# Two fp16 casts from GpSimd to ScalarE, one subtraction from GpSimd to VectorE, and a later start of hq's first half

### What does this kernel compute?

```python
def attention(x):                        # 16 heads of 8
    g = x @ Wg.T + bg;  v = x @ Wv.T + bv
    corr = (g_i . g_j) / (|g_i| |g_j| + 1e-8)
    corr = (corr * m + 1) / 2            # m: causal, 128 back
    denom = mean_j(corr) + 0.5
    fit = 1 / (denom * sum_i(1 / denom))
    P = softmax(corr * fit, masked)
    return (P @ v) @ Wo.T + bo

def ffn(x):                              # fp4_linear rounds both operands
    h = silu(fp4_linear(x, w_gate)) * fp4_linear(x, w_up)
    return fp4_linear(h, w_down)

x = layernorm(x + attention(x))
out = layernorm(x + ffn(x))
```

### What was edited?

GpSimd's two casts to fp16 (`B16` and `A16`, high pieces) become activations with Copy on ScalarE: B's behind the second tanh of batch t-3, ahead of exponential pair 1, and A's behind `values_out(t - 1, 1)`, ahead of exponential pair 2. A's low piece moves from GpSimd to VectorE, ahead of h's rounding. On GpSimd, `h_times_scale(x, 0)` waits until both halves of h are rounded, where it waited for its own half (the last three batches keep the old wait).

```diff
             def h_times_scale(x, k):
-                pool.wait_ge(s_hr, 2 * (NT * x + k) + 2)
+                pool.wait_ge(s_hr, 2 * (NT * x + (k if x >= B - 3 else 1)) + 2)
...
 # GpSimd's loop
-                if live(t + 1):
-                    pool.wait_ge(s_fit, 8 * (t + 1) + 8)
-                    need(pool, s_B, 32 * (t + 1))
-                    pool.tensor_copy(B16[:, :, 0:3:2, :], twice(Bf)).then_inc(s_Bhi, 1)
...
-                if live(t + 2):
-                    pool.wait_ge(s_gh, t + 3)
-                    need(pool, s_A, 32 * (t + 2))
-                    pool.tensor_copy(A16[:, :, 0:2, :], twice(gh)).then_inc(s_Ahi, 1)
...
-                if live(t + 2):
-                    pool.wait_ge(s_Ahi, t + 3)
-                    pool.tensor_tensor(A16[:, :, 2:4, :], twice(gh), A16[:, :, 0:2, :], ALU.subtract).then_inc(s_Alo, 1)
...
 # ScalarE's loop
                 if live(t - 3):
                     tanh(t - 3, 1)
+                if live(t + 1):
+                    act.wait_ge(s_fit, 8 * (t + 1) + 8)
+                    need(act, s_B, 32 * (t + 1))
+                    act.activation(B16[:, :, 0:3:2, :], twice(Bf), ACT.Copy).then_inc(s_Bhi, 1)
                 if t > 0:
                     exps(t, 1)
                 if live(t - 1):
                     values_out(t - 1, 1)
+                if live(t + 2):
+                    act.wait_ge(s_gh, t + 3)
+                    need(act, s_A, 32 * (t + 2))
+                    act.activation(A16[:, :, 0:2, :], twice(gh), ACT.Copy).then_inc(s_Ahi, 1)
                 exps(t, 2)
...
 # VectorE's loop, ahead of round_h
+                if live(t + 2):
+                    dve.wait_ge(s_Ahi, t + 3)
+                    dve.tensor_tensor(A16[:, :, 2:4, :], twice(gh), A16[:, :, 0:2, :], ALU.subtract).then_inc(s_Alo, 1)
```

### What did one profiled run look like?

How to read it: one execution, slowest core, us unless ns; L and a number is a source line. 1 busy time by engine, 2 the same in 40 slices (tenths; PEclk the granted TensorE clock), 3 DMA queues, 4 the chain that set the end, 5 groups by cost and what they waited for, 6 DMA issues and landing times. The chain is left out here.

```text
span 341.4 us, 12986 instructions
## 1 busy us (share of the span) xinstructions
PE 267.0 (78%) x5012; PEld 177.4 (52%) x5012; DVE 257.5 (75%) x729; ACT 214.5 (63%) x515; POOL 203.3 (60%) x473
## 2 busy tenths in 40 slices
PE   5506788879698989899999989898989989633731
PEld 4303446545466656656666565656656655513531
DVE  3724468667879998989898989898989878854631
ACT  2112454657668687888878787888788877450331
POOL 7471652616565778786869696878773453442441
PEclk9999999989899999999999999999999989995765
DMA  4123021312121323141405132332323010010000
GB/s 117 29 49 79 18 63 33 64 33 65 34 62 35 66 34 88 24 97 24 107 17 94 35 81 34 79 78 36 63 36 78 20 35 17 1 31 0 17 15 18
DMA packets 47235, 16.27 MB, mean 48 GB/s; under 512 B 35842, under 2 KB 47172, under 8 KB 47172
## 3 DMA queue, kind: packets, MB, share of 16 engines
q1 hardware_dynamic: 47172, 15.43, 21.4%
HBM read 4.93 MB, written 2.10 MB: 21 GB/s over the span
## 5 line engine op out<-in xcount | busy, mean ns | idle before, releaser
L603 ACT ACTIVATE Pm<-S 128x384 f32<-128x384 f32 x256 | 111.5, 489 | 47.1 <-PE S L794 46.8
L815 PE MATMUL OT<-Pm,gv 128*32 128x256 f32 (+1 forms) x1024 | 59.7, 354 | 0.0
L788 PE MATMUL S<-BT,AT 32*32 32x160 f16 (+4 forms) x2048 | 41.1, 225 | 14.0 <-ACT Pm L603 7.5
L518 POOL TENSOR_TENSOR hq<-hm,hs 128x352 f32<-128x352 f32 x32 | 28.2, 882 | 26.6 <-DVE hm L1231 26.6
L788 PEld LDWEIGHTS S<-BT,AT 32*32 32x32 f16 x2048 | 17.8, 88 | 48.0 <-ACT Pm L603 31.0
L815 PEld LDWEIGHTS OT<-Pm,gv 128*32 128x32 f32 x1024 | 28.1, 115 | 21.7 <-issue 7.3
L936 PE MATMUL WD<-wdT,hqT 128*128 128x128 f32 (+1 forms) x192 | 28.9, 307 | 11.1 <-ACT hqT L672 11.1
L936 PEld LDWEIGHTS WD<-wdT,hqT 128*128 128x128 f32 (+1 forms) x192 | 25.8, 213 | 13.6 <-ACT hqT L672 13.4
L794 PE MATMUL S<-mask,ident 32*32 32x96 f16 x1024 | 31.4, 208 | 0.0
L846 PE MATMUL WC<-wguT,xaT 128*128 128x352 f32 x58 | 25.6, 524 | 6.9 <-ACT xaT L699 6.4
L512 POOL TENSOR_TENSOR hn<-h,hrn 128x352 f32<-128x352 f32 x32 | 25.2, 809 | 1.3
(11 more groups left out here) (158 smaller groups left out, 638.5 us busy)
## 6 DMA issues: line engine op xcount, KB each, us to landing
xT<-x_turned_dram SPq DMA_DIRECT2D x16, 128.0 KB, 2.4
x_res<-x_dram SPq DMA_DIRECT2D x16, 128.0 KB, 2.6
out_dram<-yo SPq DMA_DIRECT2D x16, 128.0 KB, 2.4
AT<-A SPq DMA_TRANSPOSE x32, 2.5
BT<-B SPq DMA_TRANSPOSE x32, 2.5
wf<-w_down_dram SPq DMA_DIRECT2D x1, 176.0 KB, 2.4
wgv<-wgv_dram SPq DMA_DIRECT2D x1, 128.0 KB
wf<-w_gate_dram SPq DMA_DIRECT2D x1, 128.0 KB, 2.3
```

The costliest lines, as they stand in the source:

```text
L518: pool.tensor_tensor(b3(hq[:, k, 0:I]), b3(hm[:, k]), bc(hs[:, k], QB), ALU.mult).then_inc(s_hq, 1)
L603: act.activation(Pm[:, group % PR, hd % 4, :], S[:, (H * x + hd) % 3, 0:SCW], ACT.Exp, scale=1.0 / ZS).then_inc(s_exp, 1)
L788: pe.matmul(S[k0:k0 + KG, bank, at:at + n], AT[r:r + 32, x % 2, c, q:q + KG], BT[r:r + 32, x % 2, c, q:q + n], start=(kt == 0), stop=False)
L815: i = pe.matmul(OT[VP * g:VP * (g + 1), T - (q1 - q0):T], gv_flat[:, at:at + VP], Pm[:, (GROUPS * x + c) % PR, g, q0:q1], start=(kt == 0 a ...
```

### How fast was the old version?

| | |
|---|---|
| median of 3 runs | 343.06 us (341.67 to 344.02) |
| the profiled execution | 343.5 us, span 341.4 us |
| TensorE's mean granted clock | 0.943 |

### What was predicted before the run?

Chains crossing engines were taken to close the period of about 16 us a batch, no engine having much to give. 343.1 + 1.4 (+0.1 us over 14 batches) + 2.3 (start) gave about 346.8 us, between 340.5 and 352.

### Faster or slower?

New time over old: 1.032, so slower.

The changed kernel takes 353.53 us (median of 10 runs, 352.39 to 355.0) against 343.04 us before (10 runs). The ratio is 1.032, 95% interval 1.030 to 1.035. Now and then a run falls into a slower state of the chip (349.89 us for the kernel before); ratios leave such runs out. The profiled execution has a span of 351.0 us, where it was 341.4 us.

What follows compares the result with a forecast made beforehand.

Steps and rivals of the forecast that it cites:

- The stall in step 0: Step 0, ScalarE: A's cast waits for gh of batch 2 ahead of exponential pair 2; four pairs slide about 5 us.
- The give-back: Steps -1 and 0, TensorE: A's low piece comes sooner, which gives back 2 to 3 us.
- the net of the start: Start of the kernel: the exponentials' slide less what the sooner low piece gives back, counted as +2.3 us.
- ScalarE's casts in the steady step: Each batch, ScalarE: two casts of about 0.59 us fall mostly into its waits, leaving perhaps 0.15 us between exponentials.
- B's cast off the chain to rstd, and hq later: Each batch, GpSimd: chain loses B's 0.61 us cast, Newton starts about 0.5 us later; wins perhaps 0.2 us.
- VectorE's sum: Each batch, VectorE: adds A's low piece, about 0.68 us, loses 0.48 us of rounding stretch under hq; +0.2 us.
- The strongest way to the other side: Rounding's stretch and B's cast lie on the period's loop, ScalarE's casts fit its waits: 0.4 us gained per batch, about 339.5 us.

### Why was the prediction right in direction and wrong in size?

The main cause of the slowdown is ScalarE's two casts, and they cost their time in the start. With both casts put back on GpSimd alone the kernel took 342.99 us, level with the kernel before (1.001, 1.000 to 1.003), where the changed one takes 353.53 us. What is left of the change then is two effects that cancel: A's low piece on VectorE makes each steady step about 0.4 us longer, and the start is 3.6 us shorter.

The parts depend on each other. With the casts on ScalarE, A's low piece on VectorE doesn't shorten the start: put back on GpSimd alone, it left gh of batch 7 (its genes divided by their norms) at 124.07 us, where it is 124.15 us in the changed kernel, and the kernel took 349.15 us. So by that order the low piece costs 4.4 us, all behind the start, and the casts on ScalarE with the later start of hq (the last multiplication of h's rounding, on GpSimd) cost the other 6.1 us, all in the start. In either order the casts are the larger part. The prediction added up 3.7 us for the whole; it was 10.5 us.

**The stall in step 0.** The prediction said that A's cast on ScalarE would wait for gh of batch 2 ahead of exponential pair 2, and that the pairs behind it would slide by about 5 us. They slid by 5.5 us (33.84 to 39.37 us), and TensorE waited 8.11 us. With that cast moved behind pair 5 in step 0 alone the kernel took 351.2 us, 2.3 us less, and gh of batch 7 came 3.2 us sooner. So this step was right, but it is only some 2 to 3 of the 10.5 us.

**The give-back, and the net of the start: the step that failed.** The prediction counted 2 to 3 us back from the sooner low piece and a start longer by 2.3 us. At gh of batch 3 the changed kernel was 2.6 us behind, as said. But the lag then grew to 7.15 us at batch 7, and the prediction had stopped at step 0. Two things were missed.

First, B's cast also has a place in a queue. In the start it stands behind ScalarE's squares of the next genes: Bf of batch 1 (its genes times the fitness, B's cast's input) was ready at 29.04 us and cast at 32.14 us. VectorE waited 3.76 us for it, and the norms of batch 2 hang on VectorE. With the casts on GpSimd gh of batch 2 began at 35.99 us instead of 38.37 us. Some 1.5 of these 2.4 us are this queue, as the squares themselves were only 0.9 us later (31.38 against 30.45 us). Together they ate what the sooner low piece had won, 2.5 us against the kernel before: the give-back was of the size forecast, and the casts on ScalarE took it away.

Second, steps 1 to 5 have not yet the shape of the steady step. In step 1 A's cast stood ahead of exponential pair 2 again, waiting for the DMA that turns the A before it, and TensorE waited 2.04 us. With ScalarE's casts only from step 1 on, the start was still 6.9 us longer than with none and the kernel took 348.58 us, against 342.99 us with none. With them only up to step 0 the start was 7.2 us longer in the profiled run, the longest of four, and the kernel took 346.92 us. So both parts of the start carry a cost; their sizes are known only to a few us. In step 3 of the changed kernel the first layer norm's output (y1) came 17.9 us after the y1 before it, against 15.3 us with the casts on GpSimd. In that step it took 2.61 us instead of 1.42 us from TensorE's turning of `xm`, x's last multiplication, to the squares of the genes, while the granted clock showed 0.79 for the 8 us around it, a mix of the levels 2.4 and 1.2 GHz; ahead of it TensorE had been busy only 4.19 of 8 us. The Trainium skill's "TensorE: Matmul & The Clock Gate", Part 1 (What's actually happening), says that the array's clock is gated to half by default and that activity releases it. The fall to 0.79 behind the emptier stretch agrees with that; the 0.51 from 94 to 102 us came behind 8 us with TensorE busy for 6.17, so emptiness alone doesn't tell where it falls. How the lag of steps 1 to 5 splits between ScalarE's queue and this clock stays open.

**ScalarE's casts in the steady step.** The prediction left 0.15 us a step for them, beyond ScalarE's waits. The step is 16.49 us with them and 16.50 us with both on GpSimd, A's low piece being on VectorE in both, so it is nothing. They cost ScalarE 0.63 us each, and fit into waits: the layer norm's rstd now ends before ScalarE comes to y1, which no longer waits for it.

**B's cast off the chain to rstd, and hq later.** The prediction gave this pair of moves a gain of 0.2 us a step. Rstd does come earlier, but y1 then stands in ScalarE's own queue, so that part bought nothing. What hq's late start brings in the changed kernel comes on VectorE: with its old wait put back alone the kernel took 355.17 us and the step 16.67 us, 0.2 us more. Nor did Newton start 0.5 us later for it, as forecast: from `xm` to its first instruction it was 5.08 us with the old wait and 4.94 us with the new.

**VectorE's sum: the second term that was mis-sized.** The prediction took 0.68 us for A's low piece less 0.48 us for the rounding that hq had stretched, +0.2 us. Both lengths were right (0.68 us; 0.99 to 0.52 us). But hq stretches what runs under it, and it had only been moved: it now lies on the second instruction of Newton's seed, 0.50 us instead of 0.17 us. From `xm` to `rden`, the operand of TensorE's fitness sum, VectorE's stretch grew from 4.59 to 4.99 us, and that sum, behind which the projection and the next scores stand, waits 0.47 us for `rden` where it waited for nothing. With A's low piece back on GpSimd alone the stretch was 4.41 us, the wait was gone, the step 16.09 us (16.06 before), and the kernel 349.15 us. So hq's move and the casts made the stretch 0.18 us shorter and not 0.48, and A's low piece added 0.58 us. The step grew by 0.4 us, against the +0.1 us forecast. The Trainium skill's "SBUF — State Buffer", section Who interferes with whom, says that a VectorE instruction with two SBUF inputs contends with a GpSimd instruction that reads SBUF, that one in a two-port mode contends with GpSimd too, and that the one that comes second is blocked. The trace agrees for the rounding, which has two inputs and takes 0.99 us under hq and 0.52 us otherwise; the reductions keep their length of 0.41 us under hq. The seed's instruction has one input and is stretched as well, and no row shows in which mode it ran, so the reason for its stretch is open.

**The strongest way to the other side**, a gain of 0.4 us a step, did not come. It rested on the rounding's stretch and B's cast both being on the loop that sets the period, and on ScalarE's casts fitting into its waits. The last held. VectorE's stretch is on the loop in the changed kernel (4.99 and 5.17 us go with steps of 16.49 and 16.67 us), but with A's low piece on GpSimd the shorter one, 4.41 instead of 4.59 us, left the step at 16.09 us where it was 16.06 us.

### What carries over to other kernels?

An instruction that waits holds everything behind it in its engine's queue. So when work moves to another engine, ask of every step of the pipeline's start, not only of the steady one, whether its input is there when its turn comes, and follow the lag until the steady step is reached: a pair of casts that the steady step hides altogether cost some 10 us here.

Moving an engine's work away from an instruction that it slows doesn't remove the slowing, it moves it too. Look at what lies under the new place, and add it to the sum: the seed's 0.33 us took back most of the rounding's 0.47 us.

Two effects that cancel look like none. The kernel with the casts back on GpSimd timed level with the one before, yet its steady step was 0.4 us longer and its start 3.6 us shorter; a table of when each batch begins shows both.

### What did the runs show of the hardware?

- A small VectorE instruction of 0.17 us (128 x 32) took 0.50 us when it met GpSimd's multiplication of 128 x 352, and a rounding of 0.52 us took 0.99 us. They lost 0.33 and 0.47 us, so the short one lost the greater share. The seed's first instruction, also 0.17 us, took 0.33 us under the same multiplication, so the loss isn't one fixed time.
- Up to about 46 us the granted clock reads 1.00 while a group of 16 value matmuls takes 1.51 us. The same group takes 0.86 us in the steady steps, and 1.51 us again at 99.29 us in the changed kernel, where the recorded clock is 0.51 (94 to 102 us). So early in the kernel the lengths speak for the lower level, and the recorded 1.00 is not to be trusted. It holds for both kernels:

```profile
34.83 1.51 PE L815 MATMUL OT<-Pm,gv 128*32 128x256 f32 x16
```

```profile
40.33 1.51 PE L809 MATMUL OT<-Pm,gv 128*32 128x256 f32 x16
```
